# Attention step order: two maxima products side by side, value products one step earlier

### What does this kernel compute?

```python
scores = einsum('bhqd,bhkd->bhqk', q, k) * scale
bias   = transpose((rel_pe @ w_rel)[i - j + (t - 1)], (2, 0, 1))[None]
attn   = softmax(scores + bias, axis=-1)
out    = einsum('bhqk,bhkd->bhqd', attn, v)      # then @ w_out + b_out
```

### What does the change do?

Before, `slots_at` gives the products of one slot ahead of each even step. After, the products of the two slots that belong to steps 4t and 4t+2 are both issued ahead of step 4t+1. The value products of a key tile move from behind the last step of a group of four to behind its third step. VectorE's order, the buffers and their number, and all sizes stay.

```diff
-PV_AFTER = (7, 11, 15, 19, 23, 27, 31, 35)
+PV_AFTER = (6, 10, 14, 18, 22, 26, 30, 34)
...
+def products_ahead(n, j):
+
+    return itertools.chain(slots_at(n, j - 1), slots_at(n, j + 1)) if j % HG == 1 else ()
...
                 for j in range(STEPS):
-                    for slot in slots_at(n, j):
+                    for slot in products_ahead(n, j):
                         row_scores(pe, nc, stacks, slot)
                     scores_t(n * STEPS + j)
```

### What did one profiled run look like?

The page is one execution under the profiler, slowest core; times in us unless marked ns, Lnnn a source line. Parts: engine busy times, 40 slices in busy tenths (PEclk is TensorE's granted clock), DMA queues, the critical chain, the costliest instruction groups (busy, mean ns, idle before and its releaser), DMA issues. The chain is left out here.

```text
span 1111.2 us, 16494 instructions
## 1 busy us (share of the span) xinstructions
PE 909.6 (82%) x5190; PEld 286.3 (26%) x5190; DVE 817.3 (74%) x1314; ACT 685.8 (62%) x1416; POOL 557.3 (50%) x729
## 2 busy tenths in 40 slices
PE   5557999999999999999999999999987543644565
PEld 3311222222222222222222222222221322433332
DVE  5787888889889988988998898898851351222157
ACT  5714777777787777778777777877876301232213
POOL 6780020124356555635645563574567666266635
PEclk9967999999999999999999999999999666668889
DMA  5893332011342221223222222000132000620097
GB/s 139 259 252 69 105 95 62 16 37 43 75 124 86 89 94 41 54 57 93 83 85 88 53 59 48 7 7 14 47 115 87 9 2 3 179 70 21 20 401 280
DMA packets 110717, 96.35 MB, mean 87 GB/s; under 512 B 51486, under 2 KB 86592, under 8 KB 109222
## 3 DMA queue, kind: packets, MB, share of 16 engines
q1 hardware_dynamic: 93382, 88.12, 26.6%
q0 software_dynamic: 14336, 4.25, 1.8%
q10 hardware_dynamic: 2912, 2.93, 1.3%
HBM read 49.36 MB, written 65.24 MB: 103 GB/s over the span
## 5 line engine op out<-in xcount | busy, mean ns | idle before, releaser
L318 DVE TENSOR_REDUCE half_max<-s_pair 128x2 f32<-128x1024 f32 x512 | 601.8, 1217 | 78.1 <-PE s_pair L307 74.6
L1472 ACT ACTIVATE probs<-st_bank 128x512 f32<-128x512 f32 x1024 | 544.0, 603 | 171.8 <-PE st_bank L1568 159.0
L1334 POOL DMA_INDIRECT table<-rows,keys_i x256 | 255.4, 998 | 181.7 <-PE pv_bank L1577 68.9
L1568 PE MATMUL st_bank<-q_stack,k_stacks 98*128 98x512 bf16 (+1 forms) x1024 | 324.5, 388 | 13.7 <-ACT probs L1472 5.4
L1577 PE MATMUL pv_bank<-probs,values 128*9 128x512 f32 x2048 | 268.5, 596 | 3.1 <-ACT unit_out L1407 2.8
L307 PE MATMUL s_pair<-k_stacks,q_stack 64*128 64x512 bf16 x1024 | 202.5, 395 | 28.4 <-DVE half_max L318 26.0
L307 PEld LDWEIGHTS s_pair<-k_stacks,q_stack 64*128 64x128 bf16 x1024 | 49.3, 93 | 344.0 <-issue 197.5
L1568 PEld LDWEIGHTS st_bank<-q_stack,k_stacks 98*128 98x128 bf16 (+1 forms) x1024 | 77.7, 97 | 173.4 <-issue 85.8
L1786 POOL DMA_INDIRECT results<-out,ids x64 | 62.2, 972 | 51.4 <-ACT out L1848 32.7
L1223 POOL CAST shift<-minus_max 128x16 bf16<-128x16 f32 x32 | 6.5, 202 | 101.6 <-DVE minus_max L324 101.5
L1819 DVE TENSOR_TENSOR h<-s_pair,gsig 128x256 f32<-128x256 f32 x16 | 6.8, 425 | 65.0 <-issue 36.3
(11 more groups left out here) (270 smaller groups left out, 882.2 us busy)
## 6 DMA issues: line engine op xcount, KB each, us to landing
results<-zeros SPq DMA_DIRECT2D x8, 2048.0 KB
table<-blank SPq DMA_DIRECT2D x8, 772.0 KB, 6.3
probs<-table SPq DMA_DIRECT2D x16, 386.0 KB
q_stack<-q_image SPq DMA_DIRECT2D x96, 64.0 KB
k_stacks<-k_image SPq DMA_DIRECT2D x96, 64.0 KB
k_image<-k_piece SPq DMA_DIRECT2D x16, 256.0 KB, 3.3
table<-rows,keys_i POOLq DMA_INDIRECT x256
k_stacks<-results SPq DMA_DIRECT2D x2, 2048.0 KB, 17.2
```

The lines of the kernel that those rows point to most:

```text
L318: nc.vector.tensor_reduce(halves[:, h:HG:SIDE_HEADS, tile, half], stacks.s_pair[slot % S_SLOTS][:].rearrange("p (s k) -> p s k", s=SIDES), ...
L1334: pool.indirect_dma_start(out=table, out_offset=bass.IndirectOffsetOnAxis(ap=keys_i[c % 2][:, pick:pick + 1], axis=0), in_=rows[c % 2][:, ...
L1472: A.activation(probs[:, s % P_SLOTS, :], st_bank[at % ST_BANKS][:], ACT.Exp).then_inc(bank_free, 1)
L1568: M(bank(at)[:], k_stack[g][own, tile // PER, h, tile % PER * P:(tile % PER + 1) * P], q_stack[g][own, half, h, :], start=True, stop=True) ...
```

### How long did it take before?

| | |
|---|---|
| device time, median of 3 (lowest, highest) | 1091.58 us (1090.22, 1092.9) |
| span of the profiled execution | 1111.2 us |
| PE busy in the span | 909.6 us, 82% |
| DVE busy in the span | 817.3 us, 74% |
| ACT busy in the span | 685.8 us, 62% |
| PE / DVE / ACT busy, 200 to 300 us | 95.94 / 90.52 / 76.40 us |
| PE / DVE / ACT busy, 500 to 600 us | 96.28 / 90.69 / 77.42 us |
| granted TensorE clock, 200 to 800 us | 1.00 of full speed |

### Did it help?

The edit cost 1.5% of the run time.

| | before | after |
|---|---|---|
| device time, median (lowest, highest) | 1091.05 us (1090.22, 1092.9), 4 runs | 1105.91 us (1104.61, 1109.38), 4 runs |
| ratio to before | | 1.0148, 95% interval 1.0125 to 1.0171 |
| span of the profiled execution | 1111.2 us | 1103.8 us |
| first value product of unit 5 to that of unit 29 (24 units, 192 cycles of four steps) | 573.02 us | 584.98 us |

The change costs 14.9 us. The two spans can't be compared: from the start of its last value product (851.84 us) the profile of before has 259.4 us left, the changed kernel's (865.80 us) only 238.0 us, and none of the timed runs of before is as long as that profile. So the attention is compared over the same 24 units, from 192.15 to 765.17 us before and from 194.23 to 779.21 us after, where the change shows 12.0 us. Ahead of them, from the first value product on, it shows another 1.7 us.

What follows compares the result with a forecast made beforehand. The prediction took TensorE to set the pace in quiet stretches, with VectorE's bursts exposed once slack is gone. Savings of 22 and 4 us against 31 us more exposed gave about +5 us on 1091.6: 1097 us, range 1070 to 1116.

Steps and rivals of the forecast that it cites:

- the sum: Whole kernel: -22 - 4 + 31 = about +5 us on 1091.6, so about 1097 us; chance of slower 0.49.
- its two main terms: Attention: 22 us saved by cheaper cycles in the 200 to 800 us window, against 31 us more exposed VectorE work.
- one change of matmul kind cheaper: Quiet four-step cycle on TensorE: four changes between products, scores and values instead of five, each about 0.11 us; 2.59 us.
- saves 22 us over the 200 to 800 us window: Attention: the cycle falling from 2.70 to 2.59 us, over the window's 201.5 cycles, saves 22 us.
- The second product's slack: Quiet cycle: second buffer free at 2.79 us; wanted at 3.56 us before, 0.77 us slack, and at 2.80 us after, none.
- 60% of VectorE's other work: 200 to 800 us window: of 71 us of routing and statistics on VectorE, 43 us exposed, 31 us more than before.
- VectorE's bursts: VectorE's routing and statistics, 71 us in the window; without slack paid almost whole, except for 0.23 us idle per cycle.
- they find their probabilities ready: Value products, moved a step earlier: their probabilities were claimed ready either way, with no cost in the forecast.
- Another 4 us are saved ahead of that window: Before the 200 to 800 us window: about 4 us more saved.

### Why was the prediction right in direction and wrong in size?

Slightly slower was forecast, 5 us; measured were 14.9 us, inside the stated range. The main cause of the loss is the one that was forecast: two adjacent products for the row maxima, with only two buffers, leave no slack against VectorE, which reduces them. TensorE's wait for the reductions grew from 11.6 to 35.0 us over 24 of the 32 units of the attention. When each reduction read only half of its keys and took 0.69 us instead of 1.22, no such wait of 0.15 us or more was left in either order, and the same change gained 23.1 us where it had lost 14.9. With the adjacency alone, the value products left in their old place, the kernel took 1108.3 us, as slow as with both parts (1105.9); with the value products moved alone it took 1097.1 us. That the sum came out on the slower side is in part luck: its two main terms at their measured sizes, -27.0 and +23.4 us, give a slightly faster kernel.

Point by point:

- **A cycle of four steps gets one change of matmul kind cheaper, 2.59 us instead of 2.70, if the second weights load behind the first products.** Right: of 192 cycles, 100 took 2.59 to 2.65 us, and 101 had taken 2.70 or 2.71 before. The changes cost what was read from the starts: moving only the value products forward makes six changes out of five, and 132 cycles then took 2.80 to 2.84 us. The Trainium skill, TensorEngine Tiling (Array Packing), Tiling Modes, says that changing the tiling mode drains TensorE, and changing only the tile does not; the traces agree in that a change of kind costs, about 0.11 us each.
- **That saves 22 us over the 200 to 800 us window.** Somewhat too small. With the short reductions, where VectorE doesn't hold TensorE up, the changed order took 560.81 - 538.73 = 22.1 us less over the 24 units, and that although its other waits were 15.7 - 10.8 = 4.9 us longer; so the order itself saves about 27.0 us. The sum left out the cycle that turns the softmax shift: 3.19 us before, 2.64 after, since the turn now stands directly ahead of the value products. That is 0.44 us a unit beyond the one change, 10.6 us in the 24 units; with 192 x 0.11 = 21.1 us it would make 31.7, and where the other 4.7 us go stays open.
- **The second product's slack falls from 0.77 us to none.** Right: cycles of 2.63 us are those in which it waits a few hundredths, and where VectorE computes the routing weights of one sequence half the two products waited 1.11 and 0.74 us where they had waited 0.38 and 0.20.
- **60% of VectorE's other work is exposed, 31 us more than before.** Too much: 23.4 us more were measured over the 24 units. The estimate of 60% was the weakest number of the sum; it erred towards more loss, so it doesn't explain the miss.
- **The sum holds only the saving and VectorE's bursts.** This is the step that failed. Two terms were missing, put at nothing. The first is TensorE's other waits, which grew from 5.2 to 17.0 us. Of the value products the forecast said that they find their probabilities ready; they did (no wait for them is listed), but the first ones of a unit also wait for the copy of the last unit's output, for which they now come a step early (2.1 to 6.8 us). The wait for the normalised attention rose from none to 4.4, and the one ahead of the turning of the rows from none to 3.4. The second is three falls of TensorE's granted clock to 0.50, which did not exist before in these units: about 5.1 us worked out from the clock, 4.0 us from the cycles with a fall against the same cycles without. With both terms the sum is -27.0 + 23.4 + 11.8 + 5.1 = +13.3 us (+12.2 with 4.0), against 12.0 measured in the 24 units; without them it is -3.6, a slightly faster kernel.
- **Another 4 us are saved ahead of that window.** Wrong in sign: the first four units took 97.03 us instead of 95.31. While the lead of the products grows, every sixteenth step has a third product. Directly behind the other two it has to wait for a reduction that has only begun: 1.20 us of wait at one such place, against 0.66 before (6.7 us at the six of them, against 3.5), and the cycle there takes about 4.1 us instead of 3.55.

That the exposed bursts cause the wait is shown by the runs; why the normalised attention and the turning of the rows are waited for in the new order is only read from the trace, and wasn't isolated. What makes the clock fall stays open: the fall stands behind the two longest waits of such a burst, 1.11 to 1.19 and 0.65 to 0.74 us, in three of the six sequence halves, but the other three have waits and cycles as long there (4.6 to 4.7 us) and keep the clock. The Trainium skill, TensorE: Matmul & The Clock Gate, A second HAM failure mode: psum-queue depth-cycling, describes a TensorE that idles briefly and often between groups of matmuls as it cycles through PSUM, and whose clock then goes back and forth between half and full. The trace agrees in that the falls came with the new waits and went with them (none in the 24 units with short reductions), though here a fall follows two waits in one place.

### What carries over to other kernels?

Putting work of one kind side by side saves a change of kind on TensorE, but it also takes two buffers out of rotation at the same moment: before it is done, compare the last reader's end with the moment the second producer wants the buffer, in a quiet cycle and with the largest burst of the reading engine added. Where that slack is near zero, each burst of an engine that looks only 90% busy is paid on the critical engine. Whether the order itself is good can be asked by shortening the reader in both orders: here the sign turned, which says that the order pays once the reductions are shorter. Whether a third buffer would do the same wasn't tried.

### What did the runs show of the hardware?

- The small matmul that turns the softmax shift costs almost nothing directly ahead of the value products: it starts at 570.08 us (32 columns of weights) and they start at 570.09 us (9 columns each) in the changed kernel, where such a cycle takes 2.64 us against 2.59 for a plain one. Between two score steps the turn had cost some 0.5 us a unit (3.19 against 2.70).

```profile
570.08 0.23 PE L1593 MATMUL st_bank<-ident,shift 128*32 128x128 bf16 x1
570.09 1.08 PE L1582 MATMUL pv_bank<-probs,values 128*9 128x512 f32 x8
```

- Score steps on 98 and on 128 rows stand next to each other without a change's cost: in the changed kernel a pair of one of each starts 0.54 us ahead of the next kind in either order (128.19 to 128.73 us, 129.71 to 130.25 us), as pairs of equal rows did before (508.02 to 508.56 us).
- TensorE's granted clock fell to 0.50 (1.2 of 2.4 GHz) in the middle of the attention, behind waits of 1.11 and 0.74 us: from 561 to 565 us TensorE was 2.07 of 4.00 us busy at a clock of 1.00, the clock was down from shortly before 566 and back at 1.00 by 570.
